# Attention and a quantized feed-forward: probabilities turned by DMA, weight loads on another queue, squares and sums moved

**Trace summary.** One profiled execution on the slowest core, in us unless ns is written; L12 is line 12 of the kernel. 1 busy time (PEld: TensorE's weight loads), 2 busy tenths in 40 slices (PEclk: granted clock), 3 DMA queues, 4 the chain that ended last, 5 costly groups with the idle time before them and its releaser, 6 DMA issues.

```text
span 1566.4 us, 23860 instructions; the slowest of 8 cores (1555.8 to 1566.4 us)
## 1 busy us (share of the span) xinstructions
PE 1483.4 (95%) x7570; PEld 688.6 (44%) x7636; DVE 922.9 (59%) x1786; ACT 655.6 (42%) x1046; POOL 225.3 (14%) x268
## 2 busy tenths in 40 slices
PE   5999999999999999879999999999999999999996
PEld 3445545545444445334444444444444444444442
DVE  1433455544553545257668667766876866777664
ACT  4456645435323333344343443434335244443422
POOL 1100001112442431010101101110110110010000
PEclk9999999999999999989999999999999999999998
DMA  8998579973444339944535534533553553562221
GB/s 231 215 245 219 176 198 241 239 184 119 135 128 146 103 117 261 270 93 69 116 49 124 124 78 97 130 89 69 130 124 58 118 124 92 72 130 65 44 63 58
DMA packets 148139, 209.25 MB, mean 134 GB/s; under 512 B 95792, under 2 KB 102960, under 8 KB 148016
## 3 DMA queue, kind: packets, MB, share of 16 engines
q1 hardware_dynamic: 119232, 110.71, 27.2%
q0 software_dynamic: 16256, 51.39, 17.8%
q10 hardware_dynamic: 12528, 45.62, 9.7%
HBM read 146.87 MB, written 45.09 MB: 123 GB/s over the span
## 4 chain that ended last, share of the span: by engine, by line
PE 73%; issue 6%; DVE 6%; DMA 5%; ACT 4%; SPq 3%; POOL 1%; ACTq 0%; DVEq 0%; POOLq 0%
PE bank L1418 20%; PE pav L1458 19%; PE pav L1378 12%; PE bank L1352 12%; PE bank L1336 5%; SPq L623 3%; ACT med L803 3%; DVE med L1132 2%; DVE stats L1099 2%; PE bank L1314 2%; DMA med<-med 1%; DMA big<-w1t 1%; PE bank L1410 1%; DMA y1pre_h<-med 1%; PE bank L1324 1%
## 5 line engine op out<-in xcount | busy, mean ns | idle before, releaser
L1458 PE MATMUL pav<-big,med 128*128 128x512 fp8e4 x1024 | 230.3, 381 | 25.1 <-DVE med L1132 25.1
L1352 PE MATMUL bank<-big,med 128*128 128x512 bf16 (+3 forms) x1119 | 244.1, 361 | 3.0 <-DVE med L986 1.4
L1378 PE MATMUL pav<-big,med 128*128 128x512 bf16 x1033 | 230.5, 379 | 4.2 <-ACT med L793 3.0
L1418 PE MATMUL bank<-big 128*128 128x512 fp8e4 x1024 | 229.1, 382 | 0.0
L1418 PE MATMUL bank<-big,med 128*128 128x512 fp8e4 x1024 | 228.0, 381 | 0.0
L853 ACT ACTIVATE big<-bank,stats 128x512 f32<-128x512 f32 x128 | 88.1, 688 | 255.6 <-PE bank L1418 136.1
L1458 PE MATMUL pav<-big 128*128 128x512 fp8e4 x768 | 176.4, 383 | 4.4 <-ACT med L932 4.4
L1458 PEld LDWEIGHTS pav<-big,med 128*128 128x128 f16 x1024 | 99.5, 98 | 150.5 <-issue 33.8
L853 ACT ACTIVATE med<-bank,stats 128x512 f32<-128x512 f32 x128 | 87.8, 687 | 183.2 <-PE bank L1418 181.9
L1378 PEld LDWEIGHTS pav<-big,med 128*128 128x128 bf16 x1056 | 102.7, 98 | 123.4 <-issue 3.5
L1418 PEld LDWEIGHTS bank<-big 128*128 128x128 bf16 x1024 | 98.2, 98 | 122.6 <-issue 10.8
(11 more groups left out here) (110 smaller groups left out, 1511.6 us busy)
## 6 DMA issues: line engine op xcount, KB each, us to landing
med<-w1t SPq DMA_DIRECT2D x33, 512.0 KB, 9.2
y1pre_h<-med ACTq DMA_DIRECT2D x32, 512.0 KB, 6.4
med<-w2t SPq DMA_DIRECT2D x31, 512.0 KB, 5.0
med<-y1pre_h SPq DMA_DIRECT2D x24, 512.0 KB, 5.0
med<-enc POOLq DMA_DIRECT2D x24, 512.0 KB, 7.0
med<-b2r_i POOLq DMA_DIRECT2D x24, 512.0 KB, 6.6
out<-med SPq DMA_DIRECT2D x24, 512.0 KB, 6.6
med<-w1t ACTq DMA_DIRECT2D x18, 512.0 KB, 8.5
```

The lines of the kernel that those rows point to most:

```text
L1352: mm = t.matmul(b[:, 0:w], encR(e)[:, 128 * (qi % 4):128 * (qi % 4 + 1)], efm(e, 512 * s, 512 * s + w), start=(e == 0), stop=(e == 7))
L1378: mm = t.matmul(pav[:, 512 * hf:512 * (hf + 1)], AT_sb(p)[:, 128 * n:128 * (n + 1)], etm(bb)[:, 512 * hf:512 * (hf + 1)], start=(last == 1 ...
L1418: mm = t.matmul(bank[pf.slot[i, sup]][:, :], xf[:, 128 * d:128 * (d + 1)], w1tb(d)[:, 512 * sup:512 * (sup + 1)], start=False, stop=(d == 7))
L1458: mm = t.matmul(pav[:, 512 * half:512 * (half + 1)], fm(a)[:, 128 * c:128 * (c + 1)], w2b(b, c), start=(first and c == 0), stop=(c == 15), ...
```

**Old kernel.**

- median of 3 runs: 1567.38 us
- the profiled execution, own time: 1568.43 us
- its span, slowest core: 1566.4 us
- spans of the 8 cores: 1555.8 to 1566.4 us
- TensorE matmul busy: 1483.4 us, 95%
- VectorE busy: 922.9 us, 59%
- ScalarE busy: 655.6 us, 42%
- GpSimd busy: 225.3 us, 14%
- chain that ended last: TensorE 73%, issue 6%, VectorE 6%, DMA 5%, ScalarE 4%, SyncE's queue 3%

**Computes.**

```python
# attention: scores = (x R) x^T, causal mask, softmax, times x
encR = einsum('bnd,de->bne', x, R)
A = softmax(einsum('bnd,bmd->bnm', encR, x) + mask, axis=2)
x = layernorm(x + einsum('bnm,bmd->bnd', A, x))

def bitlinear(x, W, b):      # W to {-1, 0, 1} * mean|W|, x to 8 bits by its row's maximum
    w_scale = clip(mean(abs(W)), EPS);  Wq = clip(round(W / w_scale), -1, 1) * w_scale
    x_scale = clip(max(abs(x), -1), EPS); xq = clip(round(x * (127 / x_scale)), -128, 127) * (x_scale / 127)
    return einsum('bnd,hd->bnh', xq, Wq) + b

h = gelu(bitlinear(x, W1, b1))               # 1024 -> 4096
x = layernorm(x + bitlinear(h, W2, b2))      # 4096 -> 1024
```

**Patch.**

1. From tile 12 on (`TURN_AT`) a DMA transpose on SyncE's queue turns each pair of probability blocks, SBUF to SBUF, straight to where `av` reads; TensorE's transposes and ScalarE's copies of these tiles go. The slots of the probabilities are given out in pairs.
2. Weight loads into slots freed by rounding or a store (`refill`), the first four row tiles of the feed-forward part, the biases and the ternary weights (`w2_load` and the `w1q_h` loads) go from SyncE's queue to the Pool queue, in its program order.
3. ScalarE runs the two squares of a stage before its gelus. VectorE runs `fsums` directly after the first reduction, ahead of `c21_first` (P1's contribution) and `moments`.

```diff
+TURN_AT = 12
...
-W_SP = sorted([c for c in W_LOADS if c.prev is None or c.prev.free[0] != "sum"],
-              key=lambda c: -1 if c.prev is None else c.prev.freed_at)
+W_SP = [c for c in W_LOADS if c.prev is None]
+W_AFTER = {id(c.prev): c for c in W_LOADS if c.prev is not None and c.prev.free[0] != "sum"}
...
-                for s in blocks_of(o):
-                    ar.add((o, s), len(ar.index) % NA)
+                for pair in pairs_of(o):
+                    for n, s in enumerate(pair):
+                        ar.add((o, s), 2 * (n_pair % 3) + n)
+                    n_pair += 1
...
@@ sync_prog @@
+            def a_turn(o, p):
+                pair = pairs_of(o)[p]
+                n = sum(width_of(o, s) for s in pair)
+                q.wait_ge(s_exp, ar.index[o, pair[-1]] + 1)
+                before = min(p, len(pairs_of(o - 1)) - 1)
+                q.wait_ge(s_av, (n_pairs[o - 2] if o >= 2 else 0) + before + 1)
+                lo = 512 * ar.slot[o, pair[0]]
+                q.dma_start_transpose(AT_sb(p)[:, 0:n].bitcast(I16).rearrange("p (w t) -> p w t", t=128),
+                                      med[:, 12288 + lo:12288 + lo + n].bitcast(I16)).then_inc(s_atl[p], 16)
...
-            for n in range(6):
-                w2_load(n)
-            x_turn(0)
-            q.wait_ge(s_exp, n_exp)
+            for o in range(TURN_AT, NT):
+                if o == NT - 1:
+                    x_turn(0)
+                for p in range(len(pairs_of(o))):
+                    a_turn(o, p)
             y1_load(4)
             y1_load(5)
-            for n in range(6, 14):
-                w2_load(n)
-            y1_load(6)
-            y1_load(7)
...
                 if s < NP:
                     x_turn(b)
+                if s == 0:
+                    y1_load(6)
+                    y1_load(7)
...
@@ gpsimd_prog @@
+            def refill(c):
+                if id(c) in W_AFTER:
+                    to = W_AFTER[id(c)]
+                    q.dma_start(wslot(to.slot), w_src(to.chunk)).then_inc(s_wlp[to.slot], 16)
...
                 if kind == "q1":
+                    q.wait_ge(s_wr, n + 1)
+                    refill(c)
                     w_store(n)
+                elif kind == "qa":
+                    q.wait_ge(s_whi, n + 1)
+                    refill(hi)
+                    if stored is not None:
+                        q.wait_ge(s_wst[stored.slot], 16 * stored.free[1])
+                        refill(stored)
                 elif kind == "qb":
                     w_store(32 + n)
+                    stored = c
...
+            y1_first(0)
+            y1_first(1)
+            q.wait_ge(s_ps, ps.index["E", NG - 1, 7] + 1)
+            y1_first(2)
+            y1_first(3)
+            q.dma_start(b1st, b1r_i[:, :]).then_inc(s_brow, 16)
             q.wait_ge(s_nhalf, 1)
             for k in range(4):
                 enc_add(k)
+            q.wait_ge(*av_done[LASTG - 1])
+            for d in range(8):
+                q.dma_start(w1pairs(d), w1q_h[256 * (d // 2):256 * (d // 2 + 1), :].rearrange(
+                    "(p r) c -> p r c", r=2)[:, d % 2, :]).then_inc(s_w1[d], 16)
             rstd_first(0)
             rstd_first(1)
             b2_add(0)
+            for n in range(6):
+                w2_load(q, n)
+            q.wait_ge(s_exp, n_exp)
+            for n in range(6, 14):
+                w2_load(q, n)
...
@@ scalar_prog, one stage @@
-                for sup in range(4):
-                    if s < NP:
+                if s >= 2:
+                    square_second(done)
+                    square_second(done + 1)
+                if s < NP:
+                    for sup in range(4):
                         gelu(a, sup)
-                    if s <= NP:
                         copies(a, sup)
-                    if sup >= 2 and s >= 2:
-                        square_second(done + sup - 2)
...
@@ vector_prog, one stage @@
                 if s < NP:
                     red(a, 0)
-                    if s and a + 2 < NT:
-                        moments(a + 2)
+                    if s:
+                        fsums(p)
                 if 1 <= s <= NP:
                     c21_first(p)
-                if 1 <= s < NP:
-                    fsums(p)
+                if s and a + 2 < NT:
+                    moments(a + 2)
...
@@ tensor_prog @@
-                    if o >= 1:
+                    if 1 <= o <= TURN_AT:
                         for p in range(len(pairs_of(o - 1))):
                             if pair_at(o - 1, p) == s:
                                 a_transp(o - 1, p)
...
-                    t.wait_ge(s_tc, tc.index["A", o, p] + 1)
+                    if o >= TURN_AT:
+                        t.wait_ge(*at_ready[o, p])
+                    else:
+                        t.wait_ge(s_tc, tc.index["A", o, p] + 1)
```

More of the change, by code:

```diff
@@ L124, in __init__ @@
         self.freed_at = None
+        self.soft = False
 HI_SLOTS = {4: 14, 5: 24}
@@ L203 @@
 W_LOADS, W_STEPS, W_STORES, W_LANDED = weight_plan()
-W_SP = sorted([c for c in W_LOADS if c.prev is None or c.prev.free[0] != "sum"],
-              key=lambda c: -1 if c.prev is None else c.prev.freed_at)
+W_SP = [c for c in W_LOADS if c.prev is None]
+W_AFTER = {id(c.prev): c for c in W_LOADS if c.prev is not None and c.prev.free[0] != "sum"}
+for _x in range(6):
+    _n = [0, 0]
+    for _c in W_LOADS:
+        if _c.slot == _x:
+            _c.soft = id(_c.prev) in W_AFTER
+            _n[_c.soft] += 1
+            _c.nth = _n[_c.soft]
 W_NEXT = {c.prev.free[1] - 1: c for c in W_LOADS if c.prev is not None and c.prev.free[0] == "sum"}
@@ L288, in build_nc @@
         s_wld = [sem(f"s_wld{j}") for j in range(6)]
+        s_wlp = [sem(f"s_wlp{j}") for j in range(6)]
+        s_atl = [sem(f"s_atl{j}") for j in range(4)]
+        s_y1p = [sem(f"s_y1p{j}") for j in range(4)]
         s_wst = [sem(f"s_wst{j}") for j in range(4)]
@@ L513, in build_nc @@
         tc = Ring()
-        n_cp = n_sb = 0
+        n_cp = n_sb = n_pair = 0
         def t_out(key):
@@ L561, in build_nc @@
         n_exp = len(ar.index)
-        a_done = {(o, s): (s_tp, tb.index["A", o, p] + 1)
+        n_turned = {}
+        at_ready = {}
+        for o in range(TURN_AT, NT):
+            for p in range(len(pairs_of(o))):
+                n_turned[p] = n_turned.get(p, 0) + 1
+                at_ready[o, p] = (s_atl[p], 16 * n_turned[p])
+        a_done = {(o, s): at_ready[o, p] if o >= TURN_AT else (s_tp, tb.index["A", o, p] + 1)
                   for o in range(NT) for p, pair in enumerate(pairs_of(o)) for s in pair}
@@ L572, in build_nc, with landed, y1_wait, w2_load @@
                 pf.add((i, sup), sup % NSB)
+        def landed(q, c):
+            q.wait_ge((s_wlp if c.soft else s_wld)[c.slot], 16 * c.nth)
+        def y1_wait(q, k):
+            if k < 4:
+                q.wait_ge(s_y1p[k], 16)
+            else:
+                q.wait_ge(s_y1ld[k % NY], 16 * (k // NY + (1 if k % NY >= 4 else 0)))
+        def w2_load(q, n):
+            q.dma_start(w2half(n).rearrange("p (g w) -> p g w", g=4),
+                        w2q_h[n // 2, 1024 * (n % 2):1024 * (n % 2 + 1), :].rearrange(
+                            "(g p r) c -> p g (r c)", g=4, p=128)).then_inc(s_w2[n // 2], 16)
         def w_src(n):
@@ L597, in sync_prog @@
             for c in W_SP:
[L598 to L605, removed]
-                q.dma_start(wslot(c.slot), w_src(c.chunk)).then_inc(s_wld[c.slot], 16)
[L607 to L611, removed]
+                q.dma_start(wslot(c.slot), w_src(c.chunk)).then_inc(s_wld[c.slot], 16)
+            def a_turn(o, p):
[7 more added lines that the diff above has]
+                                      med[:, 12288 + lo:12288 + lo + n].bitcast(I16)).then_inc(s_atl[p], 16)
             def y1_load(k):
@@ L620, in y1_load @@
                     s_y1ld[k % NY], 16)
[L622 to L625, removed]
             def x_turn(i):
@@ L719, in w_store, with y1_first @@
                                     s_wst[c.slot], 16)
+            def refill(c):
+                if id(c) in W_AFTER:
+                    to = W_AFTER[id(c)]
+                    q.dma_start(wslot(to.slot), w_src(to.chunk)).then_inc(s_wlp[to.slot], 16)
+            def y1_first(k):
+                q.wait_ge(s_ost[k % 2], 16 * (k // 2 + 1))
+                q.dma_start(y1t(k), y1pre_h[128 * ORDER[k]:128 * (ORDER[k] + 1), :]).then_inc(s_y1p[k], 16)
             def enc_add(k):
-                q.wait_ge(s_y1ld[k % NY], 16 * (k // NY + 1))
+                y1_wait(q, k)
                 q.dma_start(y1t(k % NY), enc[128 * ORDER[k]:128 * (ORDER[k] + 1), :],
@@ L745, in gpsimd_prog @@
             late = [28, 29, 30, 31]
-            for kind, n, c, _ in W_STEPS:
+            stored = None
+            for kind, n, c, hi in W_STEPS:
                 if kind == "q1":
+                    q.wait_ge(s_wr, n + 1)
+                    refill(c)
                     w_store(n)
```

(32 more changed lines are left out.)

**Estimate beforehand.** TensorE, busy for 95% of the span, was taken to set the time. The terms, 1567 - 25 - 23 - 5 + 7, were given as 1514 us, range 1495 to 1548 us.

**Effect.** The kernel now needs 2.8% more time.

The changed kernel took 1614.99 us in the median of four runs (1598.8 to 1633.36), the kernel before 1566.59 us: 1.028 times the time, 95% interval 1.018 to 1.038. It is slower: the whole interval lies above 1, though not all of it above 1.02. The forecast of 1514 us missed by 101 us. The profiled execution took 1598.8 us and is the shortest of the four; what the others took beyond it stands in no trace. Its cores span 1571.1 to 1597.2 us, where before they spanned 1555.8 to 1566.4 us.

What follows compares the result with a forecast made beforehand.

Steps and rivals of the forecast that it cites:

- 25 us of TensorE's turns go: Attention, tiles 12 to 31: TensorE no longer turns the probabilities of 450 of 528 blocks, at 0.056 us each, saving 25 us.
- 23 us come back in the feed-forward part: Feed-forward part: earlier squares and fp16 sums remove nearly all 25.1 us of the third product's waits, saving 23 us.
- About 5 us at the hand-over: Hand-over to the feed-forward part: weight loads on the Pool queue no longer delay a transpose in SyncE's queue, saving about 5 us.
- 7 us for stalls from later landings: Attention slices with busy DMA engines: 64 added transposes, 3.4 us each undisturbed, make weight loads land later, costing 7 us.
- The sum, 1514 us: Whole kernel: the saved and added times, written as 1567 - 25 - 23 - 5 + 7, were said to give 1514 us.
- The transposes go into slices in which the DMA engines are 0.7 to 0.9 busy: Attention: 64 transposes, up to four per tile, were said to enter slices with DMA engines already 0.7 to 0.9 busy.
- The strongest way to slower: Attention: 64 transposes one at a time at 9.97 us, 640 us in about 470, ending near 1680 us; chance of slower 0.10.

**Why the prediction was wrong.**

The main cause of the loss: from tile 12 on TensorE waits 52.7 to 79.2 us per core for probabilities that the DMA transposes bring late, because weight loads share the DMA engines with them. With the turns back on TensorE and all else of the change kept, the kernel took 1540.5 us instead of 1615.0; with the transposes kept and the weight loads beside them cut to a sixteenth of their bytes, except those at the hand-over, 1542.0 us in one run. Of the waits, 33.1 to 46.7 us per core fall between 180 and 420 us; the cut took all of these away.

- *25 us of TensorE's turns go.* They went: 78 of 528 turns are left, and 450 turns at 0.056 us are 25 us. But they had been done at once when TensorE came to them; their replacement is a transfer that TensorE has to wait for.
- *23 us come back in the feed-forward part, since the fp16 sums can start 5 to 8 us sooner.* Right. The waits fell from 25.1 to 2.0 us. With the squares and sums moved alone the kernel took 1539.3 us, 0.980 times the time before; in one stage that was followed there, the first sum started 0.4 us after the last cast instead of 8.9 us.
- *About 5 us at the hand-over, since the transpose there no longer stands behind weight loads.* Missed. With the loads on the Pool queue and the turns on TensorE the kernel took 1540.5 us, and with neither moved 1539.3; the one wait of 10.0 us was still 9.2. In the whole change the hand-over lost: TensorE waits 19.7 to 35.9 us there for the transposes of the last four tiles, which took up to 26.5 us to land. That the loads of the rounded weights cause this is argued: no run cut them, and with the other loads cut the waits there stayed, at 30.1 to 38.5 us.
- *7 us for stalls from later landings.* This is the step that failed. It charged weight loads that land later, and left the transposes, on which TensorE waits, at the undisturbed 3.4 us. Beside the loads the slowest core's median was 9.7 us between 180 and 420 us and its worst 30.5 us. Each pair of blocks has to land within one tile, and the slots it reads hold up the next exponentials, so a late one stops ScalarE and TensorE together. The price was 53 to 79 us of waits, and about 13 us more: the products of `av` took 250.3 us, where the kernel with the turns on TensorE has 232.5 us for the 1,033 that were recorded of 1,056, that is an estimated 238 us for all. The granted clock fits this: between 180 and 420 us, with the stalls, it was 0.88 in the mean and one product took 254 ns in the mean; between 420 and 590 us, without a stall, these were 1.00 and 219 ns.
- *The sum, 1514 us.* Its own terms give 1567 - 25 - 23 - 5 + 7 = 1521; 1514 is the sum without the charge for stalls. The slip is 7 of the 101 us, and 1521 would have missed as well.
- *The transposes go into slices in which the DMA engines are 0.7 to 0.9 busy.* Not all of them: from about 350 to 590 us the slices before stood at 0.3 and 0.4. The part of this stretch from 420 us on is the one in which the transposes cost nothing.
- *The strongest way to slower: transposes one at a time at 10 us each, ending near 1680 us.* The size of a crowded transpose was about right as a median between 180 and 420 us (6.5 to 15.0 us over the cores); this way was given 1 chance in 10, and it did not need to hold for every transpose. Between 420 and 590 us, with loads on one queue only, they landed in 5.5 us in the median and cost nothing.

The sum with measured terms, on slowest cores of profiled executions: 1535.1 us with the turns on TensorE, less 25 for the turns, plus 79 of waits, plus 13 for the slower products is 1602; the changed kernel has 1597.2. Not run were the transposes with the loads left on SyncE's queue, so what the second load queue adds to the loss is open.

How the engines share was read from the packets, by microsecond and as medians: beside loads on two queues, 50 transpose packets of 256 bytes pass per us with 24 and 17 packets of mostly 4 KB, and 483 when alone. The Trainium skill ("DMA: Bandwidth & Descriptors", Queues, rings and completion order) says that each DMA engine goes round its queues packet by packet; the counts agree in that no queue is served by its bytes, though the transposes get two to three packets per turn. With ScalarE's loads in packets of 1 KB the transposes passed 211 instead of 105 packets per us beside that queue, but landed no sooner, so what the packet size is worth in time stays open.

**What to carry to other kernels.**

Before moving work from a busy engine to a DMA transfer that the engine then waits for, compare its landing time under the loads of that stretch, at its worst and not at its median, with the slack of one tile. A DMA share below 1 did not tell the latency here: at a share of 0.85 between 180 and 420 us, bulk loads on other queues, for which no engine waited in the stall that was followed, held up transfers of small packets on which TensorE and ScalarE waited. Changes that act in different stages are worth timing apart: here one part gave 2% and another took more than twice that.

**What the runs showed of the hardware.**

A DMA transpose of 128 x 1024 two-byte values, 3.3 us in the median in the feed-forward part of the kernel before, took up to 30.5 us on the slowest core beside loads on two other queues; in the last 15 us of one such landing the DMA engines moved 182 to 236 GB/s. In microseconds with transposes alone their packets pass at a median of 483 per us, 479 with the weight loads cut to a sixteenth, 123 to 124 GB/s, where ScalarE's queue alone makes 51.5 packets of 4 KB, 211 GB/s. The Trainium skill ("Advanced Engine Details and Errata", X-Bar Transpose (TRN2)) calls transposing transfers as fast as regular ones; between SBUF and SBUF these counts put them at about six tenths, and the measurement decides here. How much of this is the size of the packets was not separated. TensorE's granted clock was at the lower level, 0.50, while it stood idle from 205 to 215 us, and 0.65 in the mean of the next 5 us.
